# Output projection of attention: high and low parts in place of a float32 product in two passes

**Profile.** How to read it: one execution, slowest core, us unless ns; L and a number is a source line. 1 busy time by engine, 2 the same in 40 slices (tenths; PEclk the granted TensorE clock), 3 DMA queues, 4 the chain that set the end, 5 groups by cost and what they waited for, 6 DMA issues and landing times.

```text
span 966.6 us, 19716 instructions
## 1 busy us (share of the span) xinstructions
PE 840.5 (87%) x5458; PEld 704.0 (73%) x5459; DVE 581.7 (60%) x1607; ACT 441.0 (46%) x1207; POOL 322.0 (33%) x364
## 2 busy tenths in 40 slices
PE   1467999999999999999999999832999999999994
PEld 0246668668668768677777686631999999999994
DVE  0327785885885885876867758564454444445542
ACT  1314674674764764664756647451222222222221
POOL 6731321323424233334243334232233333333332
PEclk9998999999999999999999999965999999999998
DMA  6407400000000000000000000082122222222221
GB/s 155 101 9 164 117 1 1 2 1 25 0 0 25 0 15 10 0 25 0 0 25 0 0 26 2 13 323 89 29 38 39 41 41 41 41 39 39 41 41 20
DMA packets 29245, 38.13 MB, mean 39 GB/s; under 512 B 5490, under 2 KB 27091, under 8 KB 28627
## 3 DMA queue, kind: packets, MB, share of 16 engines
q1 hardware_dynamic: 17444, 26.35, 9.9%
q0 software_dynamic: 11776, 11.46, 7.8%
HBM read 24.27 MB, written 14.62 MB: 40 GB/s over the span
## 4 chain that ended last, share of the span: by engine, by line
PE 66%; DVE 13%; ACT 7%; issue 6%; SPq 2%; DMA 2%; POOL 1%; DVEq 0%; ACTq 0%; POOLq 0%
PE bank L766 13%; PE sbank L800 11%; PE bank L617 7%; PE sbank L597 7%; PE bank L585 5%; PE bank L625 5%; ACT pr L874 4%; PE bank L576 4%; PE bank L608 4%; PE bank L791 4%; DVE pr L1189 3%; DVE nmax L1175 3%; DVE kT L1088 2%; DMA v<-in_wqkv 2%; PE sbank L754 1%
## 5 line engine op out<-in xcount | busy, mean ns | idle before, releaser
L451 POOL TENSOR_SCALAR pr<-pr,rinv 128x384 f32<-128x384 f32 x96 | 118.5, 1245 | 320.6 <-DVE rinv L1179 307.8
L874 ACT ACTIVATE pr<-sbank,nmax 128x384 f32<-128x384 f32 x288 | 165.1, 585 | 72.2 <-DVE nmax L1175 72.0
L485 POOL DMA_INDIRECT out<-yv,dst x56 | 87.1, 1555 | 208.7 <-DVE yv L1387 191.1
L1175 DVE TENSOR_REDUCE nmax<-sbank 128x2 f32<-128x768 f32 x144 | 133.4, 953 | 17.4 <-PE sbank L597 12.4
L766 PE MATMUL bank<-wih,xT 96*128 x456 | 132.4, 351 | 0.4 <-issue 0.4
L608 PE MATMUL bank<-ident,pr 128*128 128x128 f32 x864 | 112.5, 276 | 18.5 <-DVE kT L1088 17.8
L608 PEld LDWEIGHTS bank<-ident,pr 128*128 128x128 f32 x864 | 96.2, 141 | 32.1 <-DVE kT L1088 28.7
L800 PE MATMUL sbank<-wo,hT 128*128 x672 | 118.4, 326 | 0.0
L585 PE MATMUL bank<-xb,wq 128*128 128x384 f32 x480 | 110.7, 363 | 1.8 <-DVE xb L1072 1.5
L800 PEld LDWEIGHTS sbank<-wo,hT 128*128 128x128 f32 x672 | 111.3, 189 | 0.0
L597 PE MATMUL sbank<-kT,qT 64*128 64x384 f32 x864 | 101.7, 358 | 4.0 <-ACT pr L874 2.4
(11 more groups left out here) (161 smaller groups left out, 1151.6 us busy)
## 6 DMA issues: line engine op xcount, KB each, us to landing
xr<-routed_rows SPq DMA_DIRECT2D x58, 97.0 KB, 1.9
wi<-in_WiT SPq DMA_DIRECT2D x1, 4608.0 KB
wo<-in_WoT SPq DMA_DIRECT2D x1, 4608.0 KB, 15.7
out<-h SPq DMA_DIRECT2D x1, 2304.0 KB, 21.6
routed_rows<-in_spare_rows SPq DMA_DIRECT2D x1, 1164.0 KB, 28.6
oT<-in_wqkv SPq DMA_DIRECT2D x1, 1152.0 KB, 10.1
v<-in_wqkv SPq DMA_DIRECT2D x2, 576.0 KB, 14.1
out<-yv,dst POOLq DMA_INDIRECT x56, 3.5
```

Of the source, the lines that this page charges most:

```text
L451: pool.tensor_scalar(pr[p % 2][:, hd, 0, :], pr[p % 2][:, hd, 0, :], rinv[:, p % 2, 0, hd:hd + 1], None, ALU.mult).then_inc(p_norm, 1)
L485: pool.indirect_dma_start(out=out, out_offset=bass.IndirectOffsetOnAxis(ap=dst[u][:, 0:1].bitcast(I32), axis=0), in_=yv[u][:], in_offset=N ...
L874: act.activation(pr[p % 2][:, hd, m, :], sbank[:, half + hd, 0:SEQ], ACT.Exp, bias=nmax[:, p % 2, m, hd:hd + 1], accum_out=rsum[:, p % 2, ...
L1175: dve.tensor_reduce(nmax[:, p % 2, m, :], sbank[:, half:half + 2, 0:SEQ], AX_X, ALU.max, negate=True).then_inc(s_max, 1)
```

**Starting point.**

- time, median of 3 runs: 968.19 us (963.81 to 968.96)
- the profiled execution: its own time / its span: 968.44 / 966.6 us
- TensorE busy: 840.5 us (87%)
- VectorE busy: 581.7 us (60%)
- ScalarE busy: 441.0 us (46%)
- mean granted TensorE clock: 0.967
- output projection on TensorE (line 625): 48.4 us, first at 158.8, last at 630.6 us

**Task.**

```python
def _L0_attn_ref(x, w_qkv, w_o):
    qkv = jnp.einsum('bpv,havn->bhapn', x, w_qkv)
    q, k, v = (qkv[:, :, 0], qkv[:, :, 1], qkv[:, :, 2])
    scores = jnp.einsum('bhqn,bhkn->bhqk', q, k) / scale
    attn = jax.nn.softmax(scores, axis=-1)
    out = jnp.einsum('bhqk,bhkn->bhqn', attn, v)
    out = out.transpose(0, 2, 1, 3).reshape(b, p, h * n)
    return jnp.einsum('bpi,ij->bpj', out, w_o)
...
h = h + _L0_attn_ref(_layernorm(h, axis=-1), L0_attn_w_qkv, L0_attn_w_o)
h = h + _L0_ffn_ref(_layernorm(h, axis=-1), ...)
```

**Change tried.** The weights of the output projection and the result of each pair of heads are kept as a high part (float32r) and a low part (what is left of the float32 value). The high part of a pair is multiplied with both parts of the weights side by side (384 columns), the low part with the high part of the weights (192 columns, added into the first half of the same bank). ScalarE copies the high part out of the bank, then VectorE subtracts it from the bank. VectorE adds the two halves of the output to `h` one after the other. The weights are split once before the first batch. The raw projection weights are staged in `pT` instead of `oT`.

```diff
-        wot = sb(at, "wot", [P, NPAIR, D])
+        wot = sb(at, "wot", [P, NPAIR, 2 * D], F32R)
+        wos = sb(at, "wos", [P, NPAIR, D])
...
-        oT = sb(at, "oT", [P, NPAIR, SEQ])
+        oT = [sb(at, f"oT{s}", [P, NPAIR, SEQ], F32R) for s in range(2)]
...
-        first_rows = oT[:].rearrange("p a b -> p (a b)")
+        first_rows = pT[:].rearrange("p a b c -> p (a b c)")
...
-            sp.dma_start(wot[:], wo).then_inc(s_wot, 16)
+            sp.dma_start(wos[:], wo).then_inc(s_wot, 16)
...
                 for p in range(NPAIR):
-                    last = pe.matmul(bank[g][:, 0:D], oT[:, p, m * P:(m + 1) * P], wot[:, p, :], start=p == 0, stop=p == NPAIR - 1)
+                    pe.matmul(bank[g][:, 0:2 * D], oT[0][:, p, m * P:(m + 1) * P], wot[:, p, :], start=p == 0, stop=False)
+                    last = pe.matmul(bank[g][:, 0:D], oT[1][:, p, m * P:(m + 1) * P], wot[:, p, 0:D], start=False, stop=p == NPAIR - 1)
...
-            pe.wait_ge(s_wot, 16)
+            pe.wait_ge(wot_split, 1)
...
+            def pair_high(b, p):
+                g = seen.ready(b)
+                act.activation(oT[0][:, p, :], bank[g][:, 0:SEQ], ACT.Copy).then_inc(o_high, 1)
+
...
             exp(0, 0, 2)
+            act.wait_ge(s_wot, 16)
+            act.activation(wot[:, :, 0:D], wos[:], ACT.Copy).then_inc(wot_high, 1)
...
                     if first and p == 0:
                         seen.skip()
                     else:
-                        seen.passed()
+                        pair_high(b, p - 1 if p else NPAIR - 1)
...
-            seen.passed()
+            pair_high(B, NPAIR - 1)
...
             def pair_copied(b, p):
 
-                g = seen.ready(b)
-                dve.tensor_copy(oT[:, p, :], bank[g][:, 0:SEQ]).then_inc(g_free[g], 1)
+                dve.wait_ge(o_high, b * NPAIR + (p + 1) % NPAIR)
+                g = seen.passed()
+                dve.tensor_tensor(oT[1][:, p, :], bank[g][:, 0:SEQ], oT[0][:, p, :].bitcast(F32), ALU.subtract).then_inc(g_free[g], 1)
...
-                dve.tensor_tensor(dst_, dst_, bank[g][:, 0:D], ALU.add).then_inc(g_free[g], 1)
+                dve.tensor_tensor(dst_, dst_, bank[g][:, 0:D], ALU.add).then_inc(o_half, 1)
+                dve.wait_ge(o_half, r * MT + m + 1)
+                dve.tensor_tensor(dst_, dst_, bank[g][:, D:2 * D], ALU.add).then_inc(g_free[g], 1)
...
+            dve.wait_ge(wot_high, 1)
+            dve.tensor_tensor(wot[:, :, D:2 * D], wos[:], wot[:, :, 0:D].bitcast(F32), ALU.subtract).then_inc(wot_split, 1)
```

More of the change, by code:

```diff
@@ L281, in fused_layer_kernel @@
         s_full, s_max, exp_done = sem("scores_ready"), sem("max_ready"), sem("exp_done")
+        o_half = sem("output_high_rows_added")
+        o_high, wot_high, wot_split = sem("pair_high_part_copied"), sem("output_weights_high_part"), sem("output_weights_split")
         s_inv, p_norm, v_norm = sem("sums_inverted"), sem("probs_normalised_on_gpsimd"), sem("probs_normalised_on_vector")
```

**Forecast.** TensorE was taken to bound the attention stage, with VectorE's work before the key subtraction on its path. From 968 us, 31 added wait, minus 3 saved in products, plus 1 for splitting, second add and longer end gave 997 us, range 980 to 1011.

**Outcome.** The kernel now needs 1.7% more time.

| | before | after |
|---|---|---|
| time, median of 4 runs | 966.26 us (963.81 to 968.96) | 982.37 us (981.39 to 984.61) |
| span of the profiled execution | 966.6 us | 979.6 us |
| attention, from the start of the first output product to that of the last batch's | 466.04 us | 479.22 us |
| TensorE busy, whole span | 840.5 us | 834.2 us |
| VectorE busy / ScalarE busy | 581.7 / 441.0 us | 582.7 / 464.6 us |

The ratio after to before is 1.0169, with a 95% interval of 1.0131 to 1.0207: the kernel became slower by 16 us, about 13 to 20. Of the 13.0 us between the two traces, 13.2 lie in the attention stage; the other stages differ by little and against each other. The executions of the kernel before lie in two groups, near 964 and near 968 us, and its trace is of the upper one, so the two traces are 13.0 us apart where the medians are 16.1 us apart.

The account below looks back on a forecast made before the run.

Parts of the forecast that it names:

- the wait for the key subtraction bounds the step: Attention stage, each head pair: VectorE's order before the key subtraction sets the end; TensorE idles 16.9 us in 45 waits.
- the waiting for ScalarE is what costs: In each step VectorE can subtract only after ScalarE's high copy (0.49 us), cannot work ahead; about 0.6 us added.
- The size of the added wait: TensorE's extra wait in attention: 19 us from 32 steps plus 16 us from 15, 35 us, taken as 31.
- TensorE's own saving: Output products on TensorE: a pair goes from 0.336 to an estimated 0.315 us, 3 us saved over 144 pairs.
- The way to the other side: Hand-over disappears in VectorE's and ScalarE's slack, narrow product costs half the wide: 9 us saved, about 960 us; chance of faster 0.08.

**Why the prediction was right in direction, and where its size was off.**

The prediction said 997 us (980 to 1011) and slower; 982.37 us were measured, 2.4 us inside the range.

**That the wait for the key subtraction bounds the step: right.** A batch has six steps, one per pair of heads. The prediction held that VectorE's work between the pair's product (its probabilities with the values) and the subtraction of the keys' low part is on TensorE's path, as TensorE waited for that subtraction in every step. These waits doubled, from 17.8 to 35.7 us, and that is the main cause of the 16 us: the change put ScalarE's copy of the pair ahead of VectorE's subtraction, and so pushed VectorE's 0.5 us for the pair out of the one stretch of a step in which VectorE had nothing else to do and the work was free. With the hand-over of the pair from ScalarE to VectorE alone, and the old products, the kernel took 984.85 us against 964.09. In the kernel before, with nothing of the change, VectorE's copy merely taken from ahead of its third maximum (the row maximum over the third tile's scores) to behind it gave 979.55 us against 964.41. Fewer of these waits are not yet less time, though: with the changed kernel's scaling of the probabilities moved behind the key subtraction they fell to 16.8 us, a step without router work was back at the 8.57 us of before (8.85 in the changed kernel), but TensorE's waits for the router's counts and rows grew, and the kernel took 983.53 us.

**That the waiting for ScalarE is what costs: the mechanism of two steps in six.** The prediction spoke of a hand-over, in which VectorE can't work ahead. In four of the six steps of a batch ScalarE copies within 0.04 to 0.22 us of the product, while TensorE makes the third scores, for which VectorE would wait in any case; there it is the lost free stretch that costs. With VectorE's subtraction moved behind the third maximum, the wait for ScalarE was gone from the loop and the kernel still took 979.43 us, and a copy of the same size on ScalarE, for which nobody waited, left the time at 966.71 us (with the new products, and the low part of the pair left out). In the other two steps ScalarE has its second exponential (over the second tile's scores) to finish, begins the copy 0.9 to 1.1 us after the product, and VectorE stands waiting 0.95 us for it, as the prediction had it. In a batch of the trace these two steps brought more than half, 1.44 of the 2.54 us by which the waits for the key subtraction grew.

**The size of the added wait: 31 us forecast, 17.9 measured. This term is the step that failed,** and it makes 13.1 of the 14.6 us between forecast and measurement. The prediction took 0.6 us (ScalarE's copy and the hand-over) for 32 steps of the first kind and 1.1 us (the copy and VectorE's operation, both in full) for 15 steps in which the second exponential comes late, 35 us, and lowered it to 31 without a row for that. In one batch, step for step, the waits for the key subtraction grew by 0.11, 0.27, 0.26 and 0.46 us in the first kind (0.35 to 0.46, 0.19 to 0.46, 0.20 to 0.46, 0.19 to 0.65), and by 0.68 and 0.76 in the second (0.82 to 1.50, 0.58 to 1.34). Two things had been left out. In steps of the first kind VectorE had to stand idle ahead of the third maximum even before, as the third scores last 0.79 us beyond the pair's product: the maximum had begun 0.71 us after the copy (320.44 against 319.73), though VectorE goes from such an operation to the next in 0.47 us. Now it begins 0.54 us after the subtraction (322.53 against 321.99), with hardly any idle time left, and against the third scores it moved by only 0.35 us (from 0.83 to 1.18 us after their start). And in steps of the second kind part of the way had been there before: from the read-out of the second exponential to the third maximum it was 0.36 us (291.78 to 292.14), and it became 1.18 (293.30 to 294.48), 0.82 more and not 1.1. With the measured 17.9 us in place of 31 the same sum gives 984 us.

**TensorE's own saving: 3 us forecast, 4.3 measured.** A pair of products went from 0.318 to 0.288 us. The prediction had divided busy times, which gave 0.336 and 0.315. That the difference came out nearly right is in part luck: a product of 192 columns with its load took 0.088 us, less than the 0.13 us of a transpose that had been taken as its bound, and the wide one 0.197, more than the 0.185 taken. The way to the other side that the prediction named, with 960 us, had asked for a narrow product at half the price of the wide one, which came true, and for a hand-over that disappears in slack, which did not. With the new products alone (the low part of the pair left out) the attention stage was 3.7 us shorter, and the whole kernel no faster, 966.07 us against 964.09. The Trainium skill (FP8 and Floating Point Precision, section TensorE Precision Notes) says that true float32 takes four passes, high and low parts each with each. By the trace this agrees in price: a float32 product of 192 columns took 0.318 us, 3.6 times the 0.088 us of a high-part product of as many columns. Three quarters of 0.318 would be 0.24 us, an estimate for three parts in place of four, and the trace shows 0.288; so the change got less than half of what the count of columns would give.

**The sum in the attention stage** by the trace: 15.9 us more wait for the key subtraction (14.9 to 30.8, between the first and the last output product), 7 x 0.54 = 3.8 less in products, 1.6 us in one product of the last batch that ran at the lower clock (below): 13.7 us, and 13.2 measured. The splitting of the weights, ahead of that stage, can't be seen: it takes 1.16 us on ScalarE and 1.36 us on VectorE, and the first output product began 1.3 us earlier than before.

The gaps in which TensorE waits for the key subtraction, ahead of its transposes, repeat in every step. The Trainium skill (Perfetto Trace Analysis, section Optimization Strategy) advises to find the gaps on the engine that one optimizes for, and what blocks it there, and the trace bears that out: TensorE's work got shorter by 4 us and the kernel longer by 16, because the change was paid for at the largest gap that recurs.

**What to carry to other kernels.**

Before work is split between two engines, look at when the receiving engine has nothing to do: an operation that lies in such a stretch is free, and costs time as soon as it falls out of it (a copy of 0.55 us moved out of it cost 15 us over 48 steps, some 0.3 us each), even where the engine is idle for a quarter of the stage, as VectorE is here. Look too at what the handing engine does just then: in the two steps of a batch in which ScalarE was still at its exponential, TensorE's wait grew by about 0.7 us, in the others by 0.1 to 0.5. Splitting a float32 operand that comes out of PSUM into high and low parts puts two operations in a row where one stood; the saving on TensorE has to pay for that at the wait that the row ends in. And a wait that grows is best sized by the idle time that is there already: start of the next operation minus end of the one before, not the sum of durations.

**What the runs showed of the hardware.**

TensorE's granted clock fell in the middle of the otherwise busy attention stage, between the first output product and that of the last batch, in six of the eight traces. In the last batch of the kernel after, a product of a pair took 3.76 us in place of 2.16, behind two waits of 1.17 and 1.16 us. TensorE's timeline there, and the stretches around it (length, busy time of each engine with instructions, granted clock, DMA share, GB/s):

```profile
623.62 0.55 PE L611 MATMUL bank<-ident,pr 128*128 128x128 f32 x3 [1.17 <-DVE pT L1205]
625.33 3.76 PE L620 MATMUL bank<-pT,v 128*64 128x384 f32 x12 [1.16 <-ACT pT L868]
```

```profile
620.20:625.30 5.10, 2.80 (x22) 1.91 (x18) 4.17 (x18) 3.98 (x12) 2.05 (x2) 0.99 0.00 0
625.30:629.10 3.80, 3.77 (x13) 1.45 (x14) 0.07 (x1) 0.00 (x0) 0.00 (x0) 0.56 0.00 0
629.10:635.00 5.90, 4.61 (x33) 3.30 (x34) 3.41 (x21) 2.81 (x7) 0.27 (x1) 1.00 0.00 1
```

The clock was at 0.99 of full, then 0.56 with TensorE busy throughout, then full again. In the kernel before, the same place has waits of 0.73 and 0.93 us, and the product takes 2.16 us at 1.00. With the scaling of the probabilities moved behind the key subtraction it came in four batches: in one of them, behind a wait of 1.16 us for the router's counts, five products took 1.97 us where the kernel after has 1.13, at a granted clock of 0.58. It needs no such long wait: with the new products alone and a copy on ScalarE that nobody waits for, it came once behind the router's products of 8 columns, where the waits around were 0.18 to 0.20 us, and in the kernel before with only VectorE's copy moved once at the same place. With the hand-over alone it came in two batches behind the router's counts, at waits of 0.49 and 0.65 us, but not in the other batches with the same waits at the same place. Before such a drop TensorE had always been idle or in small products for part of the time; which of these places brings a drop, the runs don't show. In the kernel after, the slice from 626 to 628 us stands at 0.50. The Trainium skill (TensorE: Matmul & The Clock Gate, section What's actually happening) has two levels, 1.2 and 2.4 GHz, and says that activity releases the throttle; 0.50 of full is the lower of the two, and the trace agrees. A drop made TensorE's work 1.4 to 1.7 us longer. Its batch grew by less in the runs where batches can be compared, 0.7 us (71.4 against 70.6) with the hand-over alone: TensorE's next wait for the key subtraction was 0.57 to 0.66 us there in place of 1.35. So added waits may cost a second time, as slower work behind them, but this is a small part of the 16 us.

The start of the attention stage differs from run to run by more than some changes are worth: the first output product began between 155.3 and 163.9 us in the eight traces, and not in the order of what was changed. Attention alone was therefore compared from that product on.
